# Softmax passes of a four-layer graph network: the two attentions over own logits gather each edge tile once into a ring of tiles and read it row by row

**Profiler page.** The page is one execution under the profiler, slowest core; times in us unless marked ns, Lnnn a source line. Parts: engine busy times, 40 slices in busy tenths (PEclk is TensorE's granted clock), DMA queues, the critical chain, the costliest instruction groups (busy, mean ns, idle before and its releaser), DMA issues.

```text
span 4859.5 us, 118794 instructions
## 1 busy us (share of the span) xinstructions
PE 3162.2 (65%) x31418; PEld 2808.0 (58%) x31419; DVE 2732.9 (56%) x7038; ACT 2073.2 (43%) x6193; POOL 3388.1 (70%) x3564
## 2 busy tenths in 40 slices
PE   1565565667777677566666665666666667777775
PEld 0454455556666666465556664566566556666665
DVE  4444444421111113677777776777777877777777
ACT  2122222233333333566666655666666533333332
POOL 1777777647777772777777756777777657777775
PEclk9666666689999997556666676665666777777776
DMA  5333333333333331444444424444444245555553
GB/s 139 102 109 108 105 108 108 97 94 104 109 108 108 104 108 43 116 116 116 116 116 115 114 68 119 117 116 116 116 115 117 64 146 157 157 156 157 157 157 110
DMA packets 341240, 560.09 MB, mean 115 GB/s; under 512 B 89227, under 2 KB 160435, under 8 KB 341108
## 3 DMA queue, kind: packets, MB, share of 16 engines
q0 software_dynamic: 121792, 284.25, 22.1%
q1 hardware_dynamic: 219336, 274.54, 17.5%
HBM read 485.93 MB, written 73.24 MB: 115 GB/s over the span
## 4 chain that ended last, share of the span: by engine, by line
POOL 60%; issue 25%; DVE 5%; PE 4%; DMA 3%; ACT 1%; POOLq 1%; DVEq 0%; ACTq 0%; SPq 0%
POOL rows_of_edges L1224 39%; POOL rows_of_edges L1246 21%; DMA rows_of_edges<-table,srcT 2%; PE psA L1337 1%; DMA rows_of_edges<-table,srcI 1%; PE psDS L1514 1%; DVE acc L1794 0%; PE psDS L1515 0%; PE psA L729 0%; DVE moments L640 0%; PE psA L1675 0%; DVE Ot L882 0%; ACT acc L661 0%; ACT O L661 0%; POOLq L200 0%
## 5 line engine op out<-in xcount | busy, mean ns | idle before, releaser
L1224 POOL DMA_INDIRECT rows_of_edges<-table,srcI x2112 | 2036.0, 964 | 802.3 <-issue 753.7
L1246 POOL DMA_INDIRECT rows_of_edges<-table,srcT x1330 | 1269.1, 954 | 525.9 <-issue 454.1
L1675 PE MATMUL psA<-V,O 128*128 128x144 f32 (+1 forms) x4176 | 967.4, 418 | 8.1 <-ACT psA L1611 5.6
L1675 PEld LDWEIGHTS psA<-V,O 128*128 128x128 f32 x4176 | 899.4, 309 | 15.5 <-issue 8.5
L1349 DVE TENSOR_TENSOR acc<-acc,psA 128x1024 f32 x176 | 214.9, 1221 | 726.3 <-PE psA L1337 725.9
L1514 PE MATMUL psDS<-nodeQ,Ot 128*128 x1408 | 311.9, 307 | 237.9 <-POOLq L1238 131.2
L1611 ACT COPY psA<-consts 128x1296 f32<-128x1296 f32 (+1 forms) x261 | 315.0, 1207 | 351.8 <-DVE acc L1794 351.6
L1337 PE MATMUL psA<-O,rows_of_edges 128*128 128x128 f32 x1408 | 320.7, 420 | 181.8 <-DVE rows_of_edges L1421 180.9
L1596 ACT COPY nodeMS<-newM 128x16 f32 x1408 | 307.5, 218 | 274.5 <-ACT nodeMS L1596 243.3
L1337 PEld LDWEIGHTS psA<-O,rows_of_edges 128*128 128x128 f32 x1408 | 297.0, 321 | 188.3 <-issue 188.2
L1794 DVE TENSOR_TENSOR acc<-acc,psA 128x1296 f32 (+1 forms) x261 | 381.3, 1461 | 31.9 <-PE psA L1675 5.0
(11 more groups left out here) (258 smaller groups left out, 5837.8 us busy)
## 6 DMA issues: line engine op xcount, KB each, us to landing
Ob<-onehots SPq DMA_DIRECT2D x352, 256.0 KB
Ot<-onehots_turned SPq DMA_DIRECT2D x352, 256.0 KB
rows_of_edges<-table,srcI POOLq DMA_INDIRECT x2112
onehots<-Ob SPq DMA_DIRECT2D x88, 256.0 KB
onehots_turned<-Ot SPq DMA_DIRECT2D x88, 256.0 KB
rows_of_edges<-table,srcT POOLq DMA_INDIRECT x1330
first<-first_dram SPq DMA_DIRECT2D x176, 64.0 KB
first_dram<-rows_of_edges SPq DMA_DIRECT2D x18, 384.0 KB, 5.2
```

Of the source, the lines that this page charges most:

```text
L1224: eng.indirect_dma_start(out=GT[:, p.k, j, 0:table.shape[1]], out_offset=None, in_=table, in_offset=bass.IndirectOffsetOnAxis(ap=srcI[:, p ...
L1246: eng.indirect_dma_start(out=to[:, t % (RING * G), :], out_offset=None, in_=table, in_offset=bass.IndirectOffsetOnAxis(ap=srcT[:, t:t + 1] ...
L1675: ins = eng.matmul(to, O[:, p.q, j, :], V[:, p.q, j, 0:VW], start=False, stop=j == G - 1, skip_group_check=True)
```

**Timings so far.**

| | before |
|---|---|
| median of 3 runs | 4851.99 us (4851.0 to 4856.88) |
| profiled execution, its own time | 4861.56 us |
| span of the profile | 4859.5 us |
| PE, busy | 3162.2 us (65%) |
| DVE (VectorE), busy | 2732.9 us (56%) |
| ACT (ScalarE), busy | 2073.2 us (43%) |
| POOL (GpSimd), busy | 3388.1 us (70%) |
| mean granted TensorE clock | 0.727 of full speed |
| chain that ended last | POOL 60%, issue 25%, DVE 5%, PE 4%, DMA 3% |
| of it, gathers of the softmax passes (L1224) | 39% |
| of it, gathers of the sum and MLP passes (L1246) | 21% |

**Reference program.**

```python
def _gat_conv(x, src, dst, W, a_src, a_dst, bias):
    xh = (x @ W).reshape(N, HEADS, HEAD_DIM)            # 16 heads of 8
    al_s = jnp.einsum('nhc,hc->nh', xh, a_src)
    al_d = jnp.einsum('nhc,hc->nh', xh, a_dst)
    e = jax.nn.leaky_relu(al_s[src] + al_d[dst], NEG_SLOPE)
    m = jax.ops.segment_max(e, dst, num_segments=N)
    ex = jnp.exp(e - m[dst])
    denom = jax.ops.segment_sum(ex, dst, num_segments=N)
    alpha = ex / (denom[dst] + 1e-16)
    msg = xh[src] * alpha[:, :, None]
    return jax.ops.segment_sum(msg, dst, num_segments=N).reshape(N, HID) + bias
...
h = elu(_gat_conv(x, src, dst, W1, a_src1, a_dst1, b1))
h = _gat_conv(h, src, dst, W2, a_src2, a_dst2, b2)
```

**Modification.** In the two attentions over own logits GpSimd now calls `fetch_tiles`, so it gathers 665 tiles where it gathered 704 steps. A tile can serve two steps, so a step's rows are no longer at a fixed place of the ring: the readers take the slot from a table, through registers. ScalarE gets `act_sources`, which copies the 16 source logits of each of the eight steps of group g+1 to a small buffer, after `act_stage` and ahead of `act_flags` in its turn; it no longer copies indices. `dve_prod` waits for these copies and adds the buffer. `dve_values` weighs the values in eight instructions of 128x128, one for each step, where it was one of 128x1024. The dot-product attention is left as it was, and the load of its indices moves to the second attention's end.

```diff
@@ -172,9 +172,9 @@
 
         def by_tiles(w):
 
-            size = RING * G * w
-            return (rows_of_edges[:, 0:size].rearrange("p (r g w) -> p r g w", r=RING, g=G),
-                    rows_of_edges[:, size:2 * size].rearrange("p (n w) -> p n w", w=w))
+            size, whole = RING * G * w, RING * G * 2 * D
+            return (rows_of_edges[:, 0:RING * G * D].rearrange("p (r g w) -> p r g w", r=RING, g=G),
+                    rows_of_edges[:, whole - size:whole].rearrange("p (n w) -> p n w", w=w))
 
         def wide(ap, n):
             return ap.unsqueeze(len(ap.shape)).to_broadcast([*ap.shape, n])
...
@@ -1253,9 +1253,9 @@
                 has_landed(NT - 2)
             has_landed(NT - 1)
 
-        def landed_steps(eng, p, of):
-
-            ring = by_tiles(D)[1]
+        def landed_steps(eng, p, w, of):
+
+            ring = by_tiles(w)[1]
             last = isinstance(p.g, int) and p.g == NG - 1
             at = loaded(eng, "slots", slots_of_steps, p.g, G, RING * G - 1)
             need = loaded(eng, "need", tiles_needed, p.g, 2, NT - 1, for_waits=True)
@@ -1264,7 +1264,7 @@
                 parts = [(0, G - 1, loaded(eng, "needed_last", tiles_needed, 2 * NG, 1, NT - 1, for_waits=True)[0]), (G - 1, G, NT - 1)]
             for a, z, group in parts:
                 eng.wait_ge(*landed(group))
-                if eng.engine == nc.tensor.engine:
+                if eng.engine != nc.vector.engine:
                     apart(eng)
                 for j in range(a, z):
                     ins = of(j, ring[:, bass.ds(at[j], 1), :].rearrange("p o w -> p (o w)"))
...
@@ -1466,8 +1466,6 @@
                 @block.sync
                 def _(eng):
                     sweep(eng, NG, lambda p: load_hots(eng, p, (onehot32,), (turned32,)))
-                    eng.wait_ge(*landed(NT - 1))
-                    eng.dma_start(srcT[:, :], src_steps).then_inc(src_loaded, 16)
                     phase.sync(eng)
 
                 @block.scalar
@@ -1513,7 +1511,7 @@
                             def both_rows(j, rows):
                                 eng.matmul(psD[:, j, :], Ot32[:, a.q, j, :], at_block(nodeQ, b[j], D), start=True, stop=False)
                                 return eng.matmul(psD[:, j, :], ident[:, :], rows, start=False, stop=True)
-                            landed_steps(eng, a, both_rows).then_inc(toedge.sem, 1)
+                            landed_steps(eng, a, D, both_rows).then_inc(toedge.sem, 1)
                         begin_units(eng, phase, phase.tensor, p, 0)
                         if p.has(0):
                             eng.wait_ge(*onehot32(p.g))
@@ -1536,12 +1534,12 @@
             gat = kind == "gat"
             HG, C = h * G, D // h
             VW = D + h
-            f0 = 0 if gat else D
             flatT = psT[:, :, :].rearrange("p g e -> p (g e)").bitcast(F32)
             logT, segR = flatT[0:HG, 0:P], flatT[:, P:P + HG]
             maxima = psS[:, 0:G * (h + 1)].rearrange("p (g w) -> p g w", g=G)
             edge_max = psS[:, 256:256 + HG].rearrange("p (g h) -> p g h", g=G)
-            dst_logits = psD[:, :, :].rearrange("p g e -> p (g e)")[:, 0:HG].rearrange("p (g h) -> p g h", g=G)
+            source_logits = prod[:, G - 1, :].rearrange("p (g h) -> p g h", g=G)
+            logits = psD[:, :, :].rearrange("p g e -> p (g e)")[:, 0:HG].rearrange("p (g h) -> p g h", g=G)
             factors = flatA[:, 3 * BANK:3 * BANK + HG].rearrange("p (g h) -> p g h", g=G)
             sums_at, last_sums_at = flatA[:, 0:3 * BANK], psDS[:, :]
             places, last_places = (t.rearrange("p (m e) -> p m e", e=BANK)[:, :, 0:3 * STRIDE]
@@ -1568,6 +1566,13 @@
                 for j in range(G):
                     ins = eng.copy(stageD[:, p.q, j, :], nodeD[:, bass.ds(b[j], 1), :, :].rearrange("p o k w -> p (o k w)"))
                 ins.then_inc(staged.sem, 1)
+
+            def act_sources(eng, p):
+
+                eng.wait_ge(*prodded(p.g - 1))
+                def one_step(j, rows):
+                    return eng.copy(source_logits[:, j, :], rows[:, D:D + h])
+                landed_steps(eng, p, VW, one_step).then_inc(halved.sem, 1)
 
             def act_onehot32(eng, p):
                 eng.wait_ge(*ring_hot[p.k](p.i))
@@ -1627,7 +1632,7 @@
                 eng.wait_ge(*prodded(p.g - 1))
                 for j in range(G):
                     for part in range(3):
-                        ins = eng.matmul(dst_logits[:, j, :], Ot[:, p.k, j, :], stageD[:, p.q, j, part * h:(part + 1) * h],
+                        ins = eng.matmul(logits[:, j, :], Ot[:, p.k, j, :], stageD[:, p.q, j, part * h:(part + 1) * h],
                                          start=part == 0, stop=part == 2)
                 ins.then_inc(toedge.sem, 1)
 
@@ -1691,12 +1696,12 @@
                    .then_inc(parted.sem, 1)
 
             def dve_prod(eng, p):
-                eng.wait_ge(*ring_tiles[p.k](p.i))
                 eng.wait_ge(*toedge(p.g))
                 if gat:
-                    eng.tensor_tensor(by_head(lg2[:, 0:HG]), dst_logits, GT[:, p.k, :, D:D + h], ALU.add)\
-                       .then_inc(prodded.sem, 1)
+                    eng.wait_ge(*halved(p.g))
+                    eng.tensor_tensor(by_head(lg2[:, 0:HG]), logits, source_logits[:, :, :], ALU.add).then_inc(prodded.sem, 1)
                 else:
+                    eng.wait_ge(*ring_tiles[p.k](p.i))
                     eng.tensor_tensor(prod[:, :, :], psD[:, :, :], GT[:, p.k, :, 0:D], ALU.mult).then_inc(prodded.sem, 1)
 
             def dve_logit(eng, p):
@@ -1778,8 +1783,15 @@
                 eng.wait_ge(*factor(p.g))
                 eng.wait_ge(*sums(p.g - 2))
                 v = V[:, p.q, :, 0:VW].rearrange("p g (h c) -> p g h c", h=h)
-                eng.tensor_tensor(v[:, :, :, 0:C], heads(GT[:, p.k, :, f0:f0 + D], h), wide(factors, C), ALU.mult)\
-                   .then_inc(values.sem, 1)
+                if gat:
+                    at = loaded(eng, "slots", slots_of_steps, p.g, G, RING * G - 1)
+                    for j in range(G):
+                        rows = by_tiles(VW)[1][:, bass.ds(at[j], 1), 0:D].rearrange("p o (h c) -> p (o h) c", h=h)
+                        ins = eng.tensor_tensor(v[:, j, :, 0:C], rows, wide(factors[:, j, :], C), ALU.mult)
+                    ins.then_inc(values.sem, 1)
+                else:
+                    eng.tensor_tensor(v[:, :, :, 0:C], heads(GT[:, p.k, :, D:2 * D], h), wide(factors, C), ALU.mult)\
+                       .then_inc(values.sem, 1)
 
             def dve_add(eng, p):
 
@@ -1796,7 +1808,10 @@
             with nc.Block() as block:
                 @block.gpsimd
                 def _(eng):
-                    fetch_groups(eng, NG, table, values)
+                    if gat:
+                        fetch_tiles(eng, table, values)
+                    else:
+                        fetch_groups(eng, NG, table, values)
                     phase.gpsimd(eng)
 
                 @block.sync
@@ -1809,17 +1824,22 @@
                            .then_inc(ring_first[p.k].sem, 16)
 
                     sweep(eng, NG, load)
+                    if to_x == 3:
+                        eng.wait_ge(*landed(NT - 1))
+                        eng.dma_start(srcT[:, :], src_steps).then_inc(src_loaded, 16)
                     phase.sync(eng)
 
                 @block.scalar
                 def _(eng):
                     def turn(p):
-                        if p.has(RING):
+                        if not gat and p.has(RING):
                             copy_index(eng, p.plus(RING))
                         if not gat and p.has(2):
                             turn_32(eng, p.plus(2))
                         if gat and p.has(3):
                             act_stage(eng, p.plus(3))
+                        if gat and p.has(1):
+                            act_sources(eng, p.plus(1))
                         if p.has(1):
                             act_flags(eng, p.plus(1))
                         if p.has(0):
@@ -1838,7 +1858,8 @@
                             act_note(eng, p)
                         if p.has(0) and not is_last(p):
                             act_onehot32(eng, p)
-                    eng.wait_ge(src_loaded, 16)
+                    if not gat:
+                        eng.wait_ge(src_loaded, 16)
                     sweep(eng, NG, turn, early=RING, late=1)
                     phase.scalar(eng)
 
@@ -1928,13 +1949,15 @@
                             dve_lastmax(eng, p.plus(1))
                     sweep(eng, NG, turn, early=2, late=2)
                     phase.vector(eng)
-            index.close(NG)
+            if gat:
+                halved.close(NG)
+                tiles_closed()
+            else:
+                index.close(NG)
             close((onehot32, toedge, prodded, logit, logitT, segmax, segT, flagged, lastmaxed,
```

(8 more changed lines are left out.)

**Predicted.** The prediction took a closed ScalarE-VectorE ring as the bound: 6.5 + 6.05 + 1.2 + 0.5 = 14.2 us a group against 10.2, 4.0 more, about 700 us over 2 x 88 groups. It forecast 5550 us, range 5430 to 5680.

**Effect.** Slower: a run takes 19.2% more time than it did.

The changed kernel takes 5784.41 us (median of 8 runs, 5782.04 to 5787.89) where the kernel before takes 4853.7: 930.7 us more, a ratio of 1.1917, 95% interval 1.1904 to 1.193. The direction was forecast and so was the ring between ScalarE and VectorE. The forecast of 5550 us, with 5680 us as its upper end, was too low.

A forecast was written before the change was run, and what follows sets the result against it.

The forecast's parts named there:

- the ring between ScalarE and VectorE: Two attentions: logit add waits for ScalarE's source copies, behind its whole turn; 14.2 us a group against 10.2.
- 6.5 us from add to exponential: From the logit add's start to ScalarE's first exponential, by way of maxima, add to the sums and emptying; 6.48 us.
- 6.05 us from there to the end of the staging: ScalarE, first exponential to end of staging: 6.15 us, about 0.1 less without the index copy.
- 1.2 us for the eight copies: ScalarE's eight source copies after the staging, estimated at the pitch of the staging's eight, 1.16 us.
- some 0.5 us, a guess, for register loads, waits and the two handovers: Last term of the turn between ScalarE and VectorE, guessed at some 0.5 us a group.
- The forecast turn: One group in the two attentions: about 6.5 + 6.05 + 1.2 + 0.5 = 14.2 us, against 10.2.
- the 78 saved gathers: GpSimd, 39 fewer gathers in each attention: about 100 us in all if gathers stay the bound, otherwise off the path.
- the row-by-row weighing: VectorE's weighing of values: perhaps 0.5 us more while it waits for ScalarE anyway, costing nothing.
- The way to the other side: ScalarE reaches its source copies early enough, gathers stay the bound, about 4752 us; chance of faster 0.05.

The follow-up runs named there:

- the handover alone: The kernel before, with one 128x128 source copy by ScalarE from the fixed ring of groups, which the logit add waits for; 5305.77 us against 4854.5.

**Why the prediction had the direction right and the size wrong.**

- **Main cause, as forecast.** The changed kernel is 930.7 us slower because a ring between ScalarE and VectorE sets its pace in the two attentions, 15.5 us a group where the gathers had set 10.2. The logit add of a group waits for ScalarE's copy of the sources' logits. In ScalarE's fixed order the copy comes after the node notes, the one-hot cast and the staging, and these wait for the maxima that VectorE works out after the previous add. This closes a ring one turn long. With one source copy of 0.29 us added to the kernel before, and nothing else, the time rose from 4854.5 to 5305.8 us. With the eight copies moved ahead of the notes and GpSimd's announcement moved with them, the changed kernel fell from 5784.4 to 5264.1 us. With VectorE reading the rows itself it was 5410.3 us. The same or more row-by-row work is cheaper once the order is broken, so 520 of the 930.7 us hang on the order; the other 410 us or so remain in the best variant and are not separated further.
- **The measured pieces of the ring.** In a turn without a loop edge (15.46 us) the prediction had 6.5 us from add to exponential (measured 6.49), 6.05 us from there to the end of the staging (measured 6.37, with 0.28 us of idle time ahead of the staging), and 1.2 us for the eight copies (measured 1.12). These terms held.
- **The step that failed: the term "some 0.5 us, a guess, for register loads, waits and the two handovers".** It measured 1.48 us: 1.45 us of idle ScalarE ahead of the source copies, in nearly every turn, and 0.03 us from the last copy to the add. The 1.45 us are the loads of eight slots and two tile numbers from memory into registers, one after the other, 0.55 us and 0.50 us, and register arithmetic. With these loads moved a turn ahead, into time in which ScalarE waits anyway, the kernel took 5570.7 us, 214 us less. The missing 0.98 us a group are about 170 us over 176 groups; put on the forecast of 5550 us they give 5720 us, beyond the stated range of 5430 to 5680. The Trainium skill, "DMA: Bandwidth & Descriptors", section "Latency and other measured facts", gives a floor of about 600 ns for such a load. The trace's 0.50 to 0.55 us are a little under that, and the trace decides.
- **What the sum left out: the loop edge.** ScalarE's loop grew from 305 to 395 executed instructions a round. Since then 2.4 us on average (2.35 to 2.66) pass between its branch and the next instruction, once in four groups, where it was 0.2 us. That is about 85 us over the 38 loop edges. With the loop written out there is no edge and the kernel takes 5612.6 us, 172 us less; part of the rest is shorter idle time ahead of the source copies (1.19 us a turn instead of 1.45). The Trainium skill, "Runtime: NRT & Kernel Launch", section "Instruction fetch mechanics", says that a taken branch to a target outside the engine's instruction window makes it fetch the code anew before it goes on, while the fetch of straight code is mostly hidden. The trace agrees in both: 54 instruction packets in a stretch with ten such edges, where the kernel before moved none, and no such gap in the written-out loop, though its instruction packets are 183 against 66 in the kernel before. The same section puts the window of most engines at 512 instructions; here the stall came with 395 executed instructions a round, and with VectorE reading the rows itself even with 295 in the second attention but not in the first, so the trace decides that a shorter round is no guard. Which rounds stall stays open.
- **The sum, redone.** Over whole attentions the changed kernel takes 15.5 us from add to add, against 10.2 before: 5.3 us more, over 174 intervals 925 us of the 930.7. The forecast turn was 14.2 us. To it come about 1.0 us for the register loads and 0.5 us for the loop edge (85 us over 176 groups), which is 15.7 us; the rest is small terms and the first groups of a pass, which go faster (10.3 us between the first two adds). Four turns in a row inside a pass took 17.56, 15.46, 15.22 and 14.79 us, the first of them with the loop edge.
- **Terms that were rightly put off the path.** The prediction counted the 78 saved gathers and the row-by-row weighing as worth nothing once the ring is closed. The 78 fewer gathers gave nothing: GpSimd is idle for 1050 us waiting for slots. The eight small weighings of a group take 1.67 us where one took 1.21, with 0.86 us of idle time for their own register loads, but VectorE then waits over 5 us for ScalarE in each turn.
- **The way to the other side.** A gain of 100 us, to about 4752 us, would have needed the gathers to stay the bound. No run came near it. The best variant of the change took 5264 us. Moving the source copies forward meets a second ring that the prediction did not see: a tile group's landing is announced only after the next group's slots have been released. With the source copies early, ScalarE waited 153.7 us of 640 for that announcement, and with the announcement moved forward the time fell from 5486.6 to 5264.1 us. GpSimd then sits idle for 2.85 us a group, waiting for its own gathers, where 0.30 us lie between two gathers otherwise. Whether a deeper ring of tiles would turn the change into a gain was not tried.

**What to carry to other kernels.**

Before a step moves to an engine "with slack", write down what stands ahead of it in that engine's fixed order, and what that in turn waits for: if the list leads back to the consumer, the added cost is the whole list, not the step. One instruction of 0.29 us cost 2.6 us a group here. Count what feeds an instruction through registers like work on the path. When instructions are added to a loop, look in the trace at the gap behind its branch: here it went from 0.2 to 2.4 us, once in four groups, although the branch itself was not changed.

**What the runs showed of the hardware that was not expected.**

- A loop edge costs 0.2 us on ScalarE in the kernel before and with the handover alone added (305 and 310 executed instructions a round), and 2.4 us on average in the changed kernel (395). On VectorE it is 0.2 to 0.3 us with 164 and 233, and 2.7 to 3.1 us with 318. The length of the round does not settle it: with VectorE reading the rows itself, ScalarE's round of 295 has a gap of 0.2 us in the first attention and of 2.4 to 2.7 us in the second. The time goes between the branch and the next instruction. Where no round stalls, no instruction packets move (none from 2130 to 2770 us in the kernel before); in the changed kernel 54 do. The turns of the written-out loop have no such gap.
- A load of eight values into ScalarE's registers takes 0.55 us and one of two values 0.50 us, so six more values cost 0.05 us. With such loads ahead of a copy the engine sat idle for 1.45 us; once they stood a turn earlier, 4.2 us of such idle time were left in a stretch of 640 us, where there had been 59.4.
